# The second pass over all nodes, cut into slots between the groups of the edge stages

**Trace summary.** One profiled execution on the slowest core, in us unless ns is written; L12 is line 12 of the kernel. 1 busy time (PEld: TensorE's weight loads), 2 busy tenths in 40 slices (PEclk: granted clock), 3 DMA queues, 4 the chain that ended last, 5 costly groups with the idle time before them and its releaser, 6 DMA issues. The chain is left out here.

```text
span 8589.0 us, 105522 instructions
## 1 busy us (share of the span) xinstructions
PE 5250.4 (61%) x26204; PEld 4183.8 (49%) x26204; DVE 4840.2 (56%) x12539; ACT 3705.6 (43%) x7706; POOL 4211.8 (49%) x3512
## 2 busy tenths in 40 slices
PE   1893008999999899999889507300900284086077
PEld 0783006777777688888767406200800152054044
DVE  6100137877777677777711476227506794385388
ACT  0352026777888655555522106300600385264233
POOL 1775768666666355555477303540071124502677
PEclk9896559999999999999988659755955587597588
DMA  1572166666777455555455378747965785697586
GB/s 47 182 252 93 56 197 201 230 218 226 242 239 239 173 194 191 190 192 195 159 183 195 126 248 307 241 150 250 343 202 177 271 322 201 213 346 243 193 315 248
DMA packets 623021, 1823.89 MB, mean 212 GB/s; under 512 B 104876, under 2 KB 240306, under 8 KB 622606
## 3 DMA queue, kind: packets, MB, share of 16 engines
q1 hardware_dynamic: 494398, 1558.12, 51.4%
q0 software_dynamic: 126016, 255.86, 10.8%
q10 hardware_dynamic: 2448, 8.23, 0.3%
HBM read 945.66 MB, written 884.01 MB: 213 GB/s over the span
## 5 line engine op out<-in xcount | busy, mean ns | idle before, releaser
L1787 PE MATMUL second_ps_h<-w,second_t 128*128 128x256 f32 x3136 | 712.1, 380 | 14.3 <-ACT second_t L1849 6.7
L1787 PEld LDWEIGHTS second_ps_h<-w,second_t 128*128 128x128 f32 x3136 | 581.8, 190 | 89.1 <-issue 9.4
L1483 POOL DMA_INDIRECT first_got<-sums,first_xw_in x392 | 430.0, 1097 | 360.1 <-PE first_ps_t L1509 247.1
L1762 POOL TENSOR_TENSOR second_x<-second_h3a_out,b_all 128x1024 f32<-128x1024 f32 x98 | 232.3, 2370 | 654.2 <-DVE second_x L1898 609.3
L1071 DVE SCALAR_TENSOR_TENSOR sum_run<-sum_run,not_first_d,sum_rows 128x256 f32<-128x256 f32 x588 | 285.0, 485 | 355.7 <-ACT sum_rows L1032 283.7
L1085 PE MATMUL sum_carry<-sum_run,carry_mat_d 128*128 128x256 f32 x6 | 3.7, 715 | 745.6 <-DVEq L1074 745.6
L1544 PE MATMUL first_ps_h<-w,first_zt 128*128 128x256 f32 x1568 | 453.0, 412 | 0.0
L989 POOL DMA_INDIRECT sum_rows<-h3b,loc x196 | 189.0, 964 | 477.5 <-DVEq L1042 418.0
L1555 PE MATMUL first_ps_h<-wa,first_at 128*128 128x264 f32 x1568 | 374.9, 393 | 48.8 <-DVE first_x_in L1668 41.4
L1787 PE MATMUL second_ps_h<-wp,second_tp 128*128 128x256 f32 x1568 | 363.5, 385 | 43.2 <-DVE second_h3a_out L1876 37.6
L1567 PE MATMUL first_ps_h<-wb,first_bt 128*128 128x264 f32 x1568 | 365.5, 386 | 6.3 <-ACT first_h2a_out L1628 5.0
(11 more groups left out here) (428 smaller groups left out, 16827.7 us busy)
## 6 DMA issues: line engine op xcount, KB each, us to landing
sums<-sum_run SPq DMA_DIRECT2D x112, 896.0 KB, 4.0
x<-first_x_out SPq DMA_DIRECT2D x196, 512.0 KB, 6.8
xw<-project_rows SPq DMA_DIRECT2D x98, 528.0 KB, 3.0
first_xw_in<-xw SPq DMA_DIRECT2D x98, 528.0 KB, 4.8
h2a<-first_h2a_out SPq DMA_DIRECT2D x98, 528.0 KB, 7.9
h2b<-first_h2b_out SPq DMA_DIRECT2D x98, 528.0 KB, 6.2
project_x<-in_x SPq DMA_DIRECT2D x98, 512.0 KB
first_x_in<-in_x SPq DMA_DIRECT2D x98, 512.0 KB, 6.0
```

Source lines behind the costliest of these rows:

```text
L1483: nc.gpsimd.indirect_dma_start(out=got[:, b, j, :], out_offset=None, in_=sums[:, :], in_offset=bass.IndirectOffsetOnAxis(ap=xw_in[:, b, j, ...
L1762: nc.gpsimd.tensor_tensor(x4[:, u, :, :], h3a_out[:, u % 2, :, :], b6_all[:, None, :].broadcast_to([P, GN, D]), ALU.add).then_inc(u6_done, 1)
L1787: last = nc.tensor.matmul(buf[:, j // 2, (j % 2) * D:(j % 2 + 1) * D], v[:, c, j * P:(j + 1) * P], w[:, c, :], start=c == 0, stop=c == 1)
```

**Old kernel.**

| what | value |
|---|---|
| median of three runs | 8622.51 us |
| profiled execution, its own time | 8590.78 us |
| its span | 8589.0 us |
| busy in the span: PE, DVE, ACT, POOL | 5250.4, 4840.2, 3705.6, 4211.8 us |
| mean busy share of the DMA engines, second pass (2900 to 4300 us) | 0.51 |
| `project_edges` | 4295 to 4840 us |
| first `attention`, `sum_edges`, `slot_pass` (gat_in) | to 4930, 5115, 5475 us |
| second `fetch_rows`, `attention`, `sum_edges`, `slot_pass` (gat_mid) | to 5730, 5800, 5985, 6235 us |
| third `fetch_rows`, `attention`, `sum_edges` | to 6485, 6550, 6755 us |

**Reference program.**

```python
def reference(x, src, dst, edge_attr_64, edge_weight, ...):
    x = _layernorm(x + L0_gcn_and_mlp(x))       # GCN, 2-layer MLP
    x = _layernorm(x + L1_edge_attention(x))    # 8 heads, edge features
    x = _layernorm(x + L2_two_gats(x))          # 2 GAT layers, 4 heads, self-loops
    x = _layernorm(x + L3_two_gcn_blocks(x))    # below
    return x

def _block(x, edge_index, edge_weight, g, bln, W, b):    # L3: twice, with W6 and W7
    h = _layer_norm(x, g, bln)                  # (x - mu) * rsqrt(var + EPS) * g + bln
    h = _gcn_conv(h, edge_index, edge_weight, W, b)
    return x + relu(h)
# L3 ends with x @ Wp.T + bp
```

**Patch.**

`second_pass` is gone. Its work is a class `NodeLayers` with 196 groups of two tiles, and one slot of it has one step of each stage of its pipeline, for groups that lag behind one another by up to ten slots. `Weave` deals the 207 slots out to the loop turns (tau) of `project_edges` (34), three `sum_edges` (28, 28, 25), two `slot_pass` (10, 6) and two `fetch_rows` (38, 38). x3 is loaded once instead of twice. The scale and shift of the two layer norms are no longer folded into weights and a bias row: ACT applies them as it copies turned tiles from PSUM. The two evictions of products go from DVE to ACT, the additions of b6 and b7 from POOL to DVE, and the multiplication by the attention weights in `sum_edges` from DVE to POOL. All these stages and the later slot passes and sums are straight code without loops; the slot passes that carry slots have two PSUM banks for products instead of four, and the stored x2 has four buffers instead of two.

```diff
-        def second_pass():
-            U = 6
...
+        class Weave:
+            def at(self, tau):
+                if self.nodes is None:
+                    return range(0)
+                return range(self.first + self.slots * tau // self.taus, self.first + self.slots * (tau + 1) // self.taus)
...
+        class NodeLayers:
+            M = 2
+            GROUPS = NT // 2
+            SLOTS = NT // 2 + 11
+            X3, X4, X5 = 10, 4, 2
...
+            def on_sync(self, sp, n):
+                for g in self.group(n, 0):
+                    if g >= self.X3:
+                        sp.wait_ge(self.ln_o.normed, g - self.X3 + 1)
+                    sp.dma_start(self.x3[:, g % self.X3, :, :], self.rows(x3, g)).then_inc(self.x3_landed[g % self.X3], 16)
+                for g in self.group(n, 4):
+                    sp.wait_ge(self.h6_done, g + 1)
+                    sp.dma_start(self.rows(h3a, g), self.h6[:, g % 2, :, :]).then_inc(self.h6_stored[g % 2], 16)
...
+            def on_tensor(self, pe, n):
...
+                for g in self.group(n, 3):
+                    pe.wait_ge(self.flat6, g + 1)
+                    upto(pe, self.h6_done, g, g - 1, self.GROUPS)
+                    upto(pe, self.h7_done, g, g - 3, self.GROUPS)
+                    products(self.ps_h[n % 2], self.t6[:, g % 2, :, :], w6).then_inc(self.made6, 1)
...
+                for g in self.group(n, 5):
+                    pe.wait_ge(self.ln7.normed, g + 1)
+                    upto(pe, self.flat6, g, g + 3, self.GROUPS)
+                    upto(pe, self.flat_p, g, g - 2, self.GROUPS)
+                    transposes(self.ps_t[(n + 1) % 2], self.y7[:, g % 2, :, :]).then_inc(self.turned7, 1)
...
+            def on_scalar(self, act, n):
...
+                for g in self.group(n, 1):
+                    act.wait_ge(self.x3_landed[g % self.X3], 16 * (g // self.X3 + 1))
+                    upto(act, self.turned6, g, g - 1, self.GROUPS)
+                    for j in range(self.M):
+                        last = nc.scalar.activation(self.y6[:, g % 2, j, :], self.x3[:, g % self.X3, j, :], ACT.Copy,
+                                                    scale=again[:, g * self.M + j:g * self.M + j + 1])
+                    last.then_inc(self.y6_done, 1)
...
+                for g in self.group(n, 3):
+                    act.wait_ge(self.made6, g + 1)
...
+                    nc.scalar.activation(self.h6[:, g % 2, :, :].rearrange("p j d -> p (j d)"), self.ps_h[n % 2][:, :], ACT.Copy).then_inc(self.h6_done, 1)
...
+                for g in self.group(n, 2):
+                    act.wait_ge(self.turned6, g + 1)
+                    upto(act, self.made6, g, g - 1, self.GROUPS)
+                    for c in range(2):
+                        last = nc.scalar.activation(self.t6[:, g % 2, c, :], self.ps_t[n % 2][:, c * W:(c + 1) * W], ACT.Identity,
+                                                    bias=ln_shift[:, 0, c:c + 1], scale=ln_gain[:, 0, c:c + 1])
+                    last.then_inc(self.flat6, 1)
...
         def sum_edges(...):
+                def weigh(pool, g):
+                    u = g % ahead
+                    pool.wait_ge(landed[u], per_group * (g // ahead + 1))
+                    nc.gpsimd.tensor_tensor(
+                        rows[:, u, :, :].rearrange("p j (h c) -> p j h c", h=heads),
+                        rows[:, u, :, :].rearrange("p j (h c) -> p j h c", h=heads),
+                        weights_of[:, :, g * GE:(g + 1) * GE].rearrange("p h j -> p j h")[:, :, :, None].broadcast_to([P, GE, heads, D // heads]),
+                        ALU.mult).then_inc(scaled, 1)
...
+                    for tau in range(weave.taus):
+                        if tau < EG and index is not None:
+                            gather(tau)
+                        if tau < EG and heads:
+                            weigh(pool, tau)
+                        weave.on_pool(pool, tau)
...
         def slot_pass(...):
-                ps_t = [ph.ps(f"ps_t{b}", [P, 2, GN * P]) for b in range(2)]
-                ps_h = ph.ps("ps_h", [P, 4, 512])
+                TB, HB = (2, 2) if nodes is not None else (4, 4)
+                ps_t = [ph.ps(f"ps_t{b}", [P, 512]) for b in range(TB)]
+                ps_h = [ph.ps(f"ps_h{b}", [P, 512]) for b in range(HB)]
...
-        second_pass()
...
+            nodes = NodeLayers(ph2)
...
+                project_edges(eh, et, nodes, 34)
+                attention("att1", 8, w, [eh, edge_term, et], False, False)
+                sum_edges("sum1", DST, edge_rows, None, w, 8, nodes=nodes, slots=28)
+            slot_pass("gat_in", "gat_in", {"x1": x1_own}, {"x2": x2_in, "h_out": h2a[NP:NP + EP, :]}, wa, nodes=nodes, slots=10)
...
+            self_loop_gat("gat2", h2a, 38, 28)
+            slot_pass("gat_mid", "gat_mid", {"h": h2a[NP:NP + EP, 0:D]}, {"h_out": h2b[NP:NP + EP, :]}, wb, nodes=nodes, slots=6)
+            self_loop_gat("gat3", h2b, 38, 25)
```

More of the change, by code:

```diff
@@ L981, in _, with gather @@
                 @block.gpsimd
                 def _(pool):
[L983 to L991, removed]
+                    def gather(g):
+                        u = g % ahead
+                        if g >= ahead:
+                            pool.wait_ge(rows_free, g - ahead + 1)
+                        for j in range(GE):
+                            c = g * GE + j
+                            nc.gpsimd.indirect_dma_start(
+                                out=rows[:, u, j, :], out_offset=None, in_=source,
+                                in_offset=bass.IndirectOffsetOnAxis(ap=index[:, c:c + 1], axis=0)).then_inc(landed[u], 16)
@@ L1018, in _ @@
+                    if index is None:
+                        for g in range(2):
+                            load(g)
+                    for tau in range(weave.taus):
+                        if tau + 2 < EG and index is None:
+                            load(tau + 2)
+                        if 0 <= tau - 3 < EG:
+                            store(tau - 3)
+                        weave.on_sync(sp, tau)
                     for s in range(2):
                         sp.wait_ge(stored[s], 16 * half)
-                per_group = 16 * GE if index is not None else 16
@@ L1023, in sum_edges @@
[L1023 to L1038, removed]
+                    if nodes is not None and nodes.next == nodes.SLOTS:
+                        nodes.all_stored(sp)
@@ new lines, in _, with scale @@
+                @block.scalar
+                def _(act):
+                    def scale(g):
+                        u = g % ahead
+                        act.wait_ge(landed[u], per_group * (g // ahead + 1))
+                        if factor_col is not None:
+                            act.wait_ge(factored, g + 1)
+                        for j in range(GE):
+                            last = nc.scalar.activation(rows[:, u, j, 0:D], rows[:, u, j, 0:D], ACT.Copy,
+                                                        scale=(weights_of[:, g * GE + j:g * GE + j + 1] if factor_col is None
+                                                               else factors[:, g % 2, j:j + 1]))
+                        last.then_inc(scaled, 1)
+                    for tau in range(weave.taus):
+                        if tau < EG and not heads:
+                            scale(tau)
+                        weave.on_scalar(act, tau)
@@ L1054, in add_up @@
[L1054 to L1068, removed]
+                    st = Steps(dve, chain)
@@ L1096, in fetch_rows @@
                 taken = ph.sem("taken")
+                weave = Weave(nodes, slots, EG)
                 block = ph.block()
@@ new lines, in turn @@
+                    def turn(n):
+                        s, j, b = n // GE % 2, n % GE, n % 2
+                        if n >= 2:
+                            pe.wait_ge(flat, n - 1)
+                        for c in range(2):
+                            nc.tensor.transpose(ps_t[:, b, c * P:(c + 1) * P], rows[:, s, j, c * P:(c + 1) * P], ident[:, :])
+                        for c in range(2):
+                            last = nc.tensor.transpose(ps_t[:, b, (2 + c) * P:(3 + c) * P], own[:, s, j, c * P:(c + 1) * P], ident[:, :])
+                        last.then_inc(turned, 1)
@@ new lines, in _ @@
+                    for g in range(EG):
+                        s = g % 2
+                        pe.wait_ge(landed[s], 16 * GE * (g // 2 + 1))
+                        pe.wait_ge(own_landed[s], 16 * GE * (g // 2 + 1))
+                        for n in range(g * GE, (g + 1) * GE):
+                            turn(n)
+                            if n >= 1:
+                                product(n - 1)
+                        weave.on_tensor(pe, g)
+                    product(ET - 1)
+                    weave.on_tensor(pe, EG)
@@ new lines, in _ @@
+                    for g in range(EG):
+                        for n in range(g * GE, (g + 1) * GE):
+                            b = n % 2
```

(110 more changed lines are left out.)

869 lines of the change are left out of this document (384 added, 485 removed).

**Forecast.** The prediction took the second node pass to be bound by PE (1305.80 of 1400 us busy). Its terms, -1333 + 220 + 65 + 220 + 345 = -483, with perhaps 50 us more gained, led to 8090 us, range 7750 to 8400.

**Effect.** The kernel now needs 4.4% more time.

The changed kernel takes 8999.74 us, the median of four runs (8978.55 to 9015.32), against 8622.85 us before (8582.19 to 8625.56, four runs): a ratio of 1.0445, with a 95% interval of 1.0412 to 1.0479. It is 377 us slower where 8090 us, faster, was forecast. The profiled execution took 8978.55 us, with a span of 8976.8 us.

The account below looks back on a forecast made before the run.

Parts of the forecast that it names:

- the size of the three weighted sums: In the three `sum_edges` stages with slots: 300 us each instead of 185, +345 us.
- The second pass taken out: The second node pass as a stage: its 98 groups at 13.61 us go away, -1333 us.
- The projection: In the edge projection, PE already busy 45.80 of 50 us: 34 slots come on top of its 543 us, +220 us.
- The fetches: In the two row fetches of 255 us each: 38 slots apiece make them about 365 us each, +220 us.
- The slot passes: In the two slot passes that carry slots: their 16 slots add about 65 us.
- Straight code and dropped bias products: Straight code, and bias products dropped in the later slot passes: may give 50 us more.
- POOL's multiplication: In the weighted sums, the multiplication moved to POOL: should last 4.1 us, which fits.
- The named way to end slower: Slots cross PE, ACT, DVE in order with waiting host steps; 7 us more per slot gives about 9500 us; slower 0.05.

**Why the forecast failed.**

**The main cause.** The change came out slower because each slot is a ring of waits across three engines, and the host's own work on DVE lies in that ring. DVE's factors release ACT's two normalizing copies; behind them in ACT's queue stands the eviction of the product with W6; that eviction frees the PSUM bank that the same slot's product with Wp needs; that product releases DVE's next sum; and DVE reaches the next factors only after all its other work of the turn. In a weighted sum a turn took 19.2 us, 13.2 us of DVE and then 5.9 us of ACT and PE with DVE idle, for two node tiles; the second pass of before made four in 13.61 us. Moving ACT's two evictions to the head of the slot, with nothing else changed, took the kernel from 8999.74 to 8446.62 us, 553 us less and 1.9% below the kernel before (8619.59 us beside it). That is more than the whole loss of 377 us.

**The step that failed** is the size of the three weighted sums: "I put the three sums at 300 us each instead of 185 (+345)". They took 550, 546 and 420 us, where the same marks give 209, 207 and 192 us before: +907 us. The step took busy times per slot (6.8 us of PE, 5.3 of DVE, some 7 of ACT) as if the engines overlapped freely, which for 28 slots in 300 us comes to 10.7 us a turn; the ring made it 19.2 us. The miss of 562 us is most of the 910 us between forecast and result.

**The second pass taken out, -1333 us**, was right: -1385 by the stages' limits. That the pass was bound by PE and that PE was nearly idle in sums and fetches was right as well; the idle room was there and could not be used at that order.

**The projection, +220 us**, came to +259: there PE is busy 91.28 of 100 us, so that adding busy times comes near. But the ring is in this stage too: with ACT's evictions first it took 746 us instead of 809.

**The fetches, +220 us**, came to +330 by the starts of the gathers (410.5 and 408.6 us) and to some 450 us each up to the last copy of the fetched rows, instead of 365. The ring is at work there too, 12.7 us in one turn read (6.4 of DVE, 6.3 of ACT and PE with DVE idle); with ACT's evictions first the gathers took 358.7 and 356.1 us, and 392 and 390 us went by to the last copy, near the 365 that busy times had given.

**The slot passes, +65 us**, came to +176 for 16 slots. They also gave up two of four PSUM banks for products, but that is the small part: with all slots moved out into a block of their own, and the banks still at two, the passes took 364.7 and 230.0 us, against 342.7 and 230 before. So some 22 us go to the banks and the other edits of these passes, and the other 154, nearly 10 us a slot, to the slots. PE's wait for ACT to empty a bank of products in the first pass, 94.8 us from 4450 to 4850 us, was 78.5 us before already.

**Straight code and dropped bias products, 50 us**, came to 64 us in the stages without slots from `gat_out` on; which of the edits there gave them was not separated.

**POOL's multiplication, 4.1 us, "which fits"**, took 3.75 us and did fit on POOL, but not beside DVE: an instruction of DVE with two inputs in SBUF went from 0.69 to 3.67 us next to it. This was not the main cause: with the multiplication back on DVE the kernel took 8987.84 us against 8999.74. The Trainium skill, page "SBUF — State Buffer", section "Who interferes with whom", says that a DVE instruction with two SBUF inputs contends with a GpSimd instruction that reads SBUF; the trace agrees, 0.69 us alone and 3.67 us beside one.

**The named way to end slower** had the right shape and the wrong measure. It said that each slot crosses PE, ACT and DVE several times in order with the host's steps, which is the ring; but it priced it by PE at clock 0.50, 13.6 us a slot. In the sums the granted clock was 0.70 and PE was busy only 42.54 of 100 us. It also got a chance of 0.05, although the ring can be read off the diff without any trace: in `on_scalar` the evictions stand behind the copies, in `on_tensor` the products with W6 and Wp share one bank (`n % 2`), and both sit in front of DVE's sum.

**What the forecast did not have at all:** the stores of sums queue behind loads that wait for a later add-up (issuing them first alone took 89 us off); and the first pass, whose own code the diff leaves alone, ends 67 to 77 us later in every kernel that has the change (PE 538 of 600 us busy instead of 575 from 2200 to 2800 us), which no run explained. With ACT's evictions and the stores both put first the kernel took 8381.62 us, still 292 us above the forecast, within its range, and DVE was then busy 92.67 of 100 us in the sums.

**What to carry to other kernels.**

When a pipeline is cut into slots and woven into other loops, don't price a slot by the largest busy time; draw each engine's queue in order, add the buffers shared between steps, and look for a ring that closes within one slot: its length, with all the host's work on the engines in it, is the pace. Put what frees a buffer at the head of an in-order queue, ahead of what waits for another engine in the same slot, and then look for the next ring: with the slots in a block of their own the same move gave 1.6 us of 11.7 a slot, and DVE then waited for the roots that stood behind the evictions. A store that frees a buffer goes ahead of a load that waits for a later step, on the queue that issues both.

**What the runs showed of the hardware.**

- In the first sum, DVE's SCALAR_TENSOR_TENSOR of 128x512 with two operands in SBUF took 3.67 us while POOL multiplied 128x1792 (3.75 us) and 0.69 us when that multiplication ran on DVE (2.02 us there). Moving 2.02 us of work off DVE thus cost DVE 2.98 us.
- In a sum, after 9.6 us in which PE did nothing, the product with Wp took 3.51 us at a granted clock of 0.55 (4113.6 to 4117.2 us); in the projection, after 0.6 us without work, it took 1.97 us at 1.00 (3513 to 3515 us). Some 1.5 of the 5.9 us of ACT and PE in the ring are thus the product's time near the lower of the clock's two levels. With the evictions first the mean clock of a sum's window was much the same (0.72 against 0.70), but there the products with W6 and W7, which then came soon after 5 us without PE work, took 5.07 us instead of 3.62, and the one with Wp behind them 1.89.
